# Graph network, two transformer-conv layers: edge slots in eleven chunks of 40 in place of four of 104

**Profiler page.** One profiled execution on the slowest core, in us unless ns is written; L12 is line 12 of the kernel. 1 busy time (PEld: TensorE's weight loads), 2 busy tenths in 40 slices (PEclk: granted clock), 3 DMA queues, 4 the chain that ended last, 5 costly groups with the idle time before them and its releaser, 6 DMA issues. The chain is left out here.

```text
span 3326.1 us, 36087 instructions
## 1 busy us (share of the span) xinstructions
PE 1747.5 (53%) x9674; PEld 1449.9 (44%) x9674; DVE 1828.4 (55%) x4829; ACT 1569.8 (47%) x3049; POOL 2075.0 (62%) x2157
## 2 busy tenths in 40 slices
PE   1255666765566666633333335346656553456554
PEld 1154565655344444423333334335545433346443
DVE  5767687868587777731111115244655642555646
ACT  1154664652399888710000002356667613657655
POOL 2566777770077777747777771777777037777760
PEclk9666766667788888866565657678778866778787
DMA  3532333332322222211121132444444034444430
GB/s 88 109 86 66 78 82 73 85 78 60 107 60 53 54 53 53 54 49 53 53 52 53 52 49 79 133 128 131 129 130 127 15 109 133 129 126 134 129 110 20
DMA packets 176188, 279.84 MB, mean 84 GB/s; under 512 B 52270, under 2 KB 105767, under 8 KB 176001
## 3 DMA queue, kind: packets, MB, share of 16 engines
q0 software_dynamic: 82784, 199.15, 23.3%
q1 hardware_dynamic: 92379, 76.79, 8.7%
q10 hardware_dynamic: 838, 1.60, 0.2%
HBM read 253.00 MB, written 25.19 MB: 84 GB/s over the span
## 5 line engine op out<-in xcount | busy, mean ns | idle before, releaser
L1345 POOL DMA_INDIRECT A<-tab,A x832 | 789.5, 949 | 458.9 <-issue 252.9
L1553 POOL DMA_INDIRECT A<-tab,i x832 | 796.0, 957 | 446.8 <-issue 253.0
L1378 PE MATMUL ps<-A 128*128 128x128 f32 x1664 | 346.8, 393 | 516.1 <-DMA A<-tab,A 510.9
L721 POOL DMA_INDIRECT A<-tab,A x465 | 468.0, 1006 | 221.3 <-issue 138.6
L1378 PEld LDWEIGHTS ps<-A 128*128 128x128 f32 x1664 | 320.2, 295 | 551.7 <-issue 551.7
L1686 DVE TENSOR_TENSOR A<-A,ps 128x1024 f32<-128x1024 f32 x104 | 126.9, 1220 | 482.7 <-DMA A<-tab,i 472.1
L1623 PE MATMUL ps<-A 128*128 x1664 | 277.2, 336 | 153.8 <-ACT A L1573 153.1
L1641 PE MATMUL ps<-A 128*128 128x132 f32 x1664 | 285.0, 340 | 132.7 <-ACT A L1590 110.0
L1641 PEld LDWEIGHTS ps<-A 128*128 128x128 f32 x1664 | 262.6, 244 | 176.0 <-issue 175.6
L1623 PEld LDWEIGHTS ps<-A 128*128 128x128 f32 x1664 | 263.6, 249 | 166.9 <-issue 164.1
L1400 DVE TENSOR_SCALAR A<-iota_row,A 128x128 f32<-128x128 f32 x416 | 88.6, 299 | 432.7 <-PE ps L1378 419.9
(11 more groups left out here) (421 smaller groups left out, 3320.2 us busy)
## 6 DMA issues: line engine op xcount, KB each, us to landing
A<-dl_dram SPq DMA_DIRECT2D x104, 256.0 KB
A<-tab,A POOLq DMA_INDIRECT x1297, 2.5
hid<-dl_dram SPq DMA_DIRECT2D x59, 256.0 KB, 3.4
A<-tab,i POOLq DMA_INDIRECT x832, 2.8
tab<-A SPq DMA_DIRECT2D x5, 768.0 KB, 8.4
A<-tab SPq DMA_DIRECT2D x9, 384.0 KB, 6.4
tab<-A SPq DMA_DIRECT2D x2, 1536.0 KB, 5.9
tab<-A SPq DMA_DIRECT2D x5, 512.0 KB, 7.1
```

Of the source, the lines that this page charges most:

```text
L721: g.indirect_dma_start(out=ring_b[n % NR0][:, k, 0:WA0], out_offset=None, in_=tab0, in_offset=bass.IndirectOffsetOnAxis(ap=i0[:, s:s + 1], ...
L1345: g.indirect_dma_start(out=rows_b[n % 4][:, k, :], out_offset=None, in_=table, in_offset=bass.IndirectOffsetOnAxis(ap=idx[:, s:s + 1], axis=0)
L1378: last = pe.matmul(psf[:, ds(tiles[k], P)], oh_b[n % 2][:, k * P:(k + 1) * P], rows_b[n % 4][:, k, :], start=False, stop=False, skip_group ...
L1553: g.indirect_dma_start(out=rows_b[n % NROW][:, k, :], out_offset=None, in_=tab3, in_offset=bass.IndirectOffsetOnAxis(ap=i3[:, s:s + 1], ax ...
```

**Old kernel.**

- time, median of 3: 3326.21 us (3325.96 to 3327.96)
- profiled execution, its own time: 3327.93 us
- its span: 3326.1 us
- mean granted TensorE clock: 0.728
- GpSimd (POOL) busy: 2075.0 us, 62%
- VectorE (DVE) busy: 1828.4 us, 55%
- TensorE (PE) busy: 1747.5 us, 53%
- ScalarE (ACT) busy: 1569.8 us, 47%
- L3's gathers (L1553), first and last start: 2062.6 and 3231.6 us

**Reference program.**

```python
def _transformer_conv(x, src, dst, Wq, bq, Wk, bk, Wv, bv, Ws, bs):
    q = (x @ Wq + bq).reshape(N, HEADS, CH)      # HEADS 4, CH 32
    k = (x @ Wk + bk).reshape(N, HEADS, CH)
    v = (x @ Wv + bv).reshape(N, HEADS, CH)
    alpha = (q[dst] * k[src]).sum(-1) / jnp.sqrt(jnp.asarray(CH, x.dtype))
    amax = jax.ops.segment_max(alpha, dst, num_segments=N)
    ea = jnp.exp(alpha - amax[dst])
    denom = jax.ops.segment_sum(ea, dst, num_segments=N)
    a = ea / jnp.maximum(denom, 1e-16)[dst]
    out = jax.ops.segment_sum(a[:, :, None] * v[src], dst, num_segments=N)
    out = out.reshape(N, HEADS * CH)
    return out + x @ Ws + bs

h = jax.nn.relu(_transformer_conv(x, src, dst, ...))   # weights 0
h = jax.nn.relu(_transformer_conv(h, src, dst, ...))   # weights 1
```

**Modification.** The 416 slots of the L3 layers are split into chunks of 40 (`RB`), eleven of them (`NB`), the last with 16 slots (2 groups). Groups, gathers, one-hots, matmuls and flushes stay as they are in number and size. The scan over 512 columns with `pen` repeated for each head becomes four scans of 128 columns, one for each head. Value buffers fall from 14 to 9. In L0 the preparation handles eleven chunk columns instead of four; the gathers of the edge rows for it (`R3`) move from the first block to the node stage that follows. `weigh` multiplies by the weights where they lie in PSUM, before and after.

```diff
-RB = 104
-NB = 4
-NS = RB * NB
-assert NS >= ET + NT - 1
 G = 8
+NS = -(-(ET + NT - 1) // G) * G
+RB = 40
+NB = -(-NS // RB)
+NSP = RB * NB
...
-        pen_f = sb("pen_f", [RB, NB, H, P], BF16)
-        pen_b = sb("pen_b", [RB, NB, H, P], BF16)
+        pen_f = sb("pen_f", [RB, NB, P], BF16)
+        pen_b = sb("pen_b", [RB, NB, P], BF16)
...
-                g.wait_ge(s_te, 2)
-                for b in range(NB):
-                    g.indirect_dma_start(out=R3[0:RB, b].rearrange("p q e -> p (q e)"), out_offset=None, in_=edge_tab[:, :],
-                                         in_offset=bass.IndirectOffsetOnAxis(ap=te_i[0:RB, b:b + 1], axis=0)
-                                         ).then_inc(s_R3, 16)
-                g.wait_ge(s_R3, 16 * NB)
+                g.wait_ge(s_R0, 16 * NB0)
...
+        def l0_prep_pool(g):
+            for b in range(NB):
+                g.indirect_dma_start(out=R3[0:RB, b].rearrange("p q e -> p (q e)"), out_offset=None, in_=edge_tab[:, :],
+                                     in_offset=bass.IndirectOffsetOnAxis(ap=te_i[0:RB, b:b + 1], axis=0)
+                                     ).then_inc(s_R3, 16)
+            g.wait_ge(s_R3, 16 * NB)
...
                     def later_slots():
-                        do(v.tensor_copy(A2[0:RB, 2048:4096], A2[0:RB, 8192:10240].bitcast(I32)))
...
-                        v.memset(pen_f[:, :, :, 0:1], -BIG)
-                        v.memset(pen_b[:, :, :, P - 1:P], -BIG)
-                        do(v.tensor_tensor(TMP[0:RB, :, 0:P - 1], Kr[:, :, 1:P], Kr[:, :, 0:P - 1], ALU.is_equal))
-                        for h in range(H):
-                            v.tensor_scalar(pen_f[:, :, h, 1:P], TMP[0:RB, :, 0:P - 1], -1.0, BIG, ALU.add, ALU.mult)
-                            ins = v.tensor_scalar(pen_b[:, :, h, 0:P - 1], TMP[0:RB, :, 0:P - 1], -1.0, BIG, ALU.add, ALU.mult)
-                        do(ins)
+                        v.memset(pen_f[:, :, 0:1], -BIG)
+                        v.memset(pen_b[:, :, P - 1:P], -BIG)
+                        do(equal(pen_f[:, :, 1:P], Kr[:, :, 1:P], Kr[:, :, 0:P - 1], TMP[0:RB, :, 0:P - 1]))
+                        do(v.tensor_copy(pen_b[:, :, 0:P - 1], pen_f[:, :, 1:P]))
...
                     first_slots()
+                    v.wait_ge(s_R3, 16 * NB)
+                    do(v.tensor_copy(Rf[0:RB], R3[0:RB]))
                     first_chains()
                     later_slots()
...
         GC = RB // G
-        NG = NB * GC
-        NROW, NVAL = 4, 14
+        NG = NS // G
+        NROW, NVAL = 4, 9
...
-                        do(v.tensor_tensor_scan(dst[:, ::st], pen_c[:, ::st], src[:, ::st], -BIG, ALU.add, ALU.max))
+
+                        def runs():
+                            for h in range(H):
+                                ins = v.tensor_tensor_scan(heads(dst)[:, h, ::st], pen[:, c, ::st], heads(src)[:, h, ::st], -BIG,
+                                                           ALU.add, ALU.max)
+                            do(ins)
+
+                        runs()
...
                     for c in range(NB + 1):
                         if c:
-                            v.load(base_regs, baseI[0:1, (c - 1) * GC:c * GC])
+                            here = min(GC, NG - (c - 1) * GC)
+                            v.load(base_regs[0:here], baseI[0:1, (c - 1) * GC:(c - 1) * GC + here])
...
                         for j in range(GC):
                             m, n = (c - 1) * GC + j, c * GC + j
-                            if c:
+                            if 0 <= m < NG:
                                 weigh(m)
-                                if j:
-                                    flush(m - 1, bases[j - 1])
-                            if c < NB:
+                            if j and 0 < m <= NG:
+                                flush(m - 1, bases[j - 1])
+                            if n < NG:
                                 scores(n)
```

More of the change, by code:

```diff
@@ L39 @@
 EREST = E - (ET - 1) * P
-RB = 104
-NB = 4
-NS = RB * NB
-assert NS >= ET + NT - 1
 G = 8
-NI = NS // (2 * G)
-assert NI * 2 * G == NS
+NS = -(-(ET + NT - 1) // G) * G
+RB = 40
+NB = -(-NS // RB)
+NSP = RB * NB
 XW = H * P
@@ L125, in build @@
         edge_tab = dram("edge_tab", [ET, 4 * P], I32)
-        dl_dram = dram("dl_dram", [NS * P], BF16)
+        dl_dram = dram("dl_dram", [NSP * P], BF16)
         dl0_dram = dram("dl0_dram", [NS0 * P], BF16)
@@ L158, in build @@
         baseI = sb("baseI", [1, NS // G], I32)
-        pen_f = sb("pen_f", [RB, NB, H, P], BF16)
-        pen_b = sb("pen_b", [RB, NB, H, P], BF16)
+        pen_f = sb("pen_f", [RB, NB, P], BF16)
+        pen_b = sb("pen_b", [RB, NB, P], BF16)
         pcar_f = sb("pcar_f", [RB, NB, 1])
         pcar_b = sb("pcar_b", [RB, NB, 1])
-        pch_f = sb("pch_f", [H, NS])
-        pch_b = sb("pch_b", [H, NS])
+        pch_f = sb("pch_f", [H, NSP])
+        pch_b = sb("pch_b", [H, NSP])
         x = sb("x", [P, NT, D])
@@ L188, in build @@
         R3 = A2[:, 8192:8192 + NB * 512].bitcast(I32).rearrange("p (b q e) -> p b q e", b=NB, q=4)
-        tn128, tnc, tnc0, tn42, SEAM = PR[:, 0:4], PR[:, 4:8], PR[:, 8:20], PR[:, 20:32], PR[:, 32:44]
+        tn128, tnc, tnc0, tn42, SEAM = PR[:, 68:68 + NB], PR[:, 80:80 + NB], PR[:, 8:20], PR[:, 20:32], PR[:, 32:44]
         CIf, CIb, DIF, FAC = PR[:, 44:48], PR[:, 48:52], PR[:, 52:56], PR[:, 56:60]
@@ L201, in build @@
         sval0, sval = A1[:, 4112:4112 + NB0], A1[:, 4128:4128 + NB]
-        te0, te = A1[:, 4136:4136 + NB0], A1[:, 4152:4152 + NB]
-        te0_i, te_i = A1[:, 4160:4160 + NB0].bitcast(I32), A1[:, 4176:4176 + NB].bitcast(I32)
+        te0, te = A1[:, 4140:4140 + NB0], A1[:, 4152:4152 + NB]
+        te0_i, te_i = A1[:, 4164:4164 + NB0].bitcast(I32), SMI[:, 208:208 + NB]
         rows1 = [A1[0:1, 4200 + NS0 * k:4200 + NS0 * (k + 1)] for k in range(4)]
@@ L393, in _ @@
                 do(v.tensor_copy(offI0, off))
-                v.wait_ge(s_R3, 16 * NB)
+        def l0_prep_pool(g):
[4 more added lines that the diff above has]
+            g.wait_ge(s_R3, 16 * NB)
         hT = A3[:, 0:NT * P].rearrange("p (t n) -> p t n", t=NT)
@@ L427, in node_stage @@
         def node_stage(tag, prods, norm=True, prep_v=None, prep_pe=None, prep_sp=None, table_sp=None,
-                       after_v=None, have=False):
+                       after_v=None, have=False, prep_pool=None):
             s_c, s_var, s_std, s_h, s_ht, s_htc, s_w, s_wd, s_mm, s_st, s_pw, s_pwc = (
@@ L452, in node_stage, with _ @@
             with nc.Block() as block:
+                if prep_pool:
+                    @block.gpsimd
+                    def _(g):
+                        prep_pool(g)
                 @block.sync
@@ L635, in build @@
         Rf = A2[:, 2048:2048 + NB * 512].rearrange("p (b q e) -> p b q e", b=NB, q=4)
[L636 to L639, removed]
+        DL, I1f = (A3[:, 1408 * k:1408 * (k + 1)].rearrange("p (b e) -> p b e", b=NB) for k in range(2))
+        VAL, TMP = (A2[:, 9700 + 1408 * k:11108 + 1408 * k].rearrange("p (b e) -> p b e", b=NB) for k in range(2))
+        DLB = A2[:, 14280:14984].bitcast(BF16).rearrange("p (b e) -> p b e", b=NB)
         KK0 = A2[:, 1536:1632].rearrange("p (a b h) -> p a b h", a=2, b=NB0)
[L641 to L646, removed]
+        KK = A2[:, 1632:1720].rearrange("p (a b h) -> p a b h", a=2, b=NB)
+        PL = A2[:, 1720:1808].rearrange("p (a b h) -> p a b h", a=2, b=NB)
+        Kr = A2[0:RB, 0:1408].rearrange("p (b e) -> p b e", b=NB)
+        LO, HI = A2[:, 2048:2464].bitcast(I32), A2[:, 2464:2880].bitcast(I32)
+        HIf, VT = A2[:, 2880:3296], A2[:, 3296:3712]
+        tf, tb = A2[0:1, 3712:4128], A2[0:1, 4128:4128 + NS // G]
+        tg, th = A2[0:1, 4200:4616], A2[0:1, 4616:5032]
+        KL, KF, KT = A2[:, 5100:5101 + NSP], A2[:, 5600:5601 + NSP], A2[0:H, 6100:6100 + NSP]
         QUANT = [DL, Rf[:, :, 1, :], I1f]
@@ L829, in _ @@
                     for b in range(NB):
-                        last = pe.transpose(ps[0:RB, SCR, 16 + b * H:16 + (b + 1) * H],
+                        last = pe.transpose(ps[0:RB, SCR, (NB + b) * H:(NB + b + 1) * H],
                                             KF[0:H, 1 + b * RB:1 + (b + 1) * RB], ident[0:H, 0:H])
@@ L931, in first_slots @@
                     def first_slots():
-                        key, dl, t2 = (A2[0:RW0, o:o + NB0 * P].rearrange("p (b e) -> p b e", b=NB0) for o in (0, 10240, 11776))
+                        key = A2[0:RW0, 0:NB0 * P].rearrange("p (b e) -> p b e", b=NB0)
+                        dl, t2 = (A3[0:RW0, o:o + NB0 * P].rearrange("p (b e) -> p b e", b=NB0) for o in (0, 1536))
                         do(v.tensor_copy(key, R0[0:RW0, :, 0, :]))
@@ L949, in first_chains @@
                     def first_chains():
-                        KLc, KFc, kt = A2[0:H, 4608:4608 + NS0 + 1], A2[0:H, 5120:5120 + NS0 + 1], A2[0:H, 5632:5632 + NS0]
```

(84 more changed lines are left out.)

**Predicted.** GpSimd's row gathers pace each layer, so only the tail behind the last one can shorten: -30 us there, +10 lag, +10 preparation make -10; with less lag -17, the likeliest. Predicted 3309 us, range 3288 to 3338.

**Effect.** The edit saved 0.93% of the run time.

| | before | after |
|---|---|---|
| time, median of 4 | 3327.09 us (3325.96 to 3330.68) | 3297.27 us (3294.66 to 3301.48) |
| ratio | | 0.9907, 95% interval 0.9893 to 0.9921 |
| span of the profiled execution | 3326.1 us | 3292.8 us |
| mean granted TensorE clock | 0.728 | 0.727 |

The account below looks back on a forecast made before the run.

Parts of the forecast that it names:

- GpSimd's gathers set the pace and stay as they are: Transformer-conv layers: 832 row gathers, some 1.26 us a slot, about 524 us for a layer's 52 groups, left alone by the change.
- The end of a layer is the chain of the last two scans: After the last landing: the chunk before still has its scan, then the last scan follows; some 15 us a layer saved.
- The terms inside those 55 us: Layer tail: scan gap 22.9 us, then 6.8 each; three groups at 3.5, some 3 us drain, then 31.6 us.
- No slack in a chunk of five groups: ScalarE per chunk: 22.9 + 4 x 6.8 = 50.1 us, almost exactly what GpSimd takes for five groups.
- lag of some 5 us a layer: End of each layer: lag of 2 to 8 us may reach it, taking 5 us a layer off the saving.
- Scans by head cost 1 us a chunk: Chunk scans: four fixed costs in place of one add some 1 us; narrower copies give some back.
- Preparation costs 10 us more in the first layer: First layer: 11 x 128 instead of 4 x 128 elements per partition on VectorE, more transposes, an estimated 10 us later.
- The sum: Whole kernel: -30 + 10 for lag + 10 for preparation = -10 us.
- less lag: Whole kernel: with less lag than the sum allows, -17 us, taken as the likeliest.
- The strongest way to a slower kernel: Catch-up groups at 7.8 us, half the chunks 54 us, GpSimd stalls some 20 us a layer; about 3350 us; slower 0.20.

**Why the prediction was right, and where its sizes were off.**

The forecast was 3309 us, 17 us less than before, in a range of 3288 to 3338; measured were 3297.27 us, 29.8 us less (ratio 0.9907). The direction and the mechanism held, the size was too small. The main cause of the gain is the work left behind the last gather of each transformer-conv layer: the groups whose weights aren't known until the last two scans are over. The stretch from the last gather to the normalisation fell from 73.5 to 55.6 us and from 73.7 to 58.2 us, 33.4 us in all. It is shown, not only argued: with chunks of 104 slots (and their 14 value buffers) put back and all else of the change kept, the stretches were 74.0 and 74.1 us and the kernel took 3327.09 us.

- *GpSimd's gathers set the pace and stay as they are.* Right: 523.4 us a layer before, 521.8 after, for the same 416 gathers. The step from gather to gather was 1.25 to 1.26 us in every kernel that ran, and 1.32 us only where the scans were run twice and buffers were lacking. The page "DMA: Bandwidth & Descriptors" of the Trainium skill, section "SWDGE vs HWDGE vs iDMA", has software on GpSimd compute the descriptors of the DMAs that it issues. The trace fits that, though it can't show what GpSimd computes: a gather cost GpSimd 0.953 us and 0.30 us of issue, against 0.957 and 0.30 us before the change, while VectorE's work grew from 1828.4 to 1978.4 us.
- *The end of a layer is the chain of the last two scans, not only the last chunk.* Right, and the part that a quick look would miss. I put the time from the last landing to the last flush at 55 us, where it was 70.3 us. With 2.8 us from issue to landing it measured 52.6 and 55.2 us (55.6 and 58.2 from the last gather's start to the normalisation). With chunks of 80 slots, where the last chunk has the same two groups but the one before has ten, the kernel took 3330.56 us and gained nothing. With chunks of 48 (last chunk four groups, six before) the stretches were 52.5 and 49.5 us and the time 3289.95 us.
- *The terms inside those 55 us.* They came close partly by luck, since two errors offset each other. Between the copy of the last values and the last scan I counted three groups of 3.5 us and 3 us to drain, 13.5 us; it was four groups and 18.7 and 20.3 us, the later flushes 4.1 us apart. For the last scan and its two groups I took 31.6 us from a row that starts at a copy and so also holds the scoring of a group; it was 27.0 and 26.8 us.
- *No slack in a chunk of five groups: 50.1 us of ScalarE against 50 us of gathers, so lag of some 5 us a layer reaches the end.* The first half held; the lag is the term that was mis-sized most. A scan's gap was 22.1 us in the middle, after 22.9 before; with 104-slot chunks put back and the scans by head kept it was 23.3 us, so the narrower operations give back more than the scans by head take. A chunk then costs 22.1 + 4 x 6.8 = 49.3 us against 50.2 us of gathers, and ScalarE waited 0.2 to 0.8 us for rows at the end of nearly every chunk in layer one: no lag builds up from chunk to chunk. I expected 30 us less behind the last gathers and gave 10 back for lag; it was 33.4 us less. How near the edge it is showed when the scans were run twice: 5.6 us more of scan a chunk, a chunk of 54.7 us, 93.7 us more in the whole kernel, where two last scans of each layer alone would have cost some 22.
- *Scans by head cost 1 us a chunk.* Too much: four scans of 128 columns take 1.36 us, one of 512 took 1.22, so four sets add 0.56 us.
- *Preparation costs 10 us more in the first layer.* The work was sized well, its effect wasn't. With four chunk columns put back VectorE reached the end of the preparation at 157.8 us, with eleven at 167.0, 9.2 us later (159.8 before the change). But with four columns L3 began at 2068.2 us and with eleven at 2066.3, so no delay of L3 by this work is shown; against the kernel before it began 3.7 us later. I had taken 221.3 us of idle time against 138.6 of issue as a sign that the gather stream of the first layer stalls; 60.0 of it is the wait before the very first gather and only 22.6 us are stalls within it, so the row said less than I read into it.
- *The sum.* It came to -10 us, and I set -17 as likeliest for "less lag", a step that wasn't worked out. The sum lacked 23.3 us against the profiles (-33.3 us): 13.4 behind the last gathers (20 expected with the lag, 33.4 measured), 6.3 in the preparation and 3.6 in the gathers and the stretch between the layers.
- *The strongest way to a slower kernel, 7.8 us a catch-up group at TensorE's lower clock.* It didn't happen: after a scan the groups followed every 6.8 us, paced by ScalarE, whose rows follow each other without idle time. TensorE's two matmul sets of a group did stretch, from 4.1 to 5.7 us after the scan at 2521 us, and even so fit into the 6.8 us. Between 2200 and 2500 us the granted clock was 0.77 after and 0.80 before. Where TensorE had been nearly idle during the last scan, the lower level shows: 0.50 from 2629 to 2639 us, with 16 matmuls in 3.88 us, against 1.96 us at 1.00 from 2609 to 2617 us.

**What to carry to other kernels.**

In a pipeline where results wait for a pass over the whole chunk, the end costs what is left of the last two chunks, and smaller chunks shorten it only if both are small. Nor is the smallest last chunk the best one: with six and four groups the end was shorter than with five and two. Reckon the other bound at once: the pass's own time and the catch-up of a chunk must fit into the time in which the pacing engine brings the chunk (here 49.3 us into 50.2), since just beyond that the cost is paid in every chunk, not once. Before a row of idle time is taken as a sign of stalls, subtract issue and the wait for the very first start.

**What the runs showed of the hardware.**

The mean duration of an instruction in a row of like ones isn't its cost. The groups of the changed kernel list the 128-column scans with a mean of 0.399 us, while busy time over count is 60.3/176 = 0.34 us. Four in a row take 1.36 us and eight 2.76, so each further one costs 0.35 us; so the times of neighbours overlap by some 0.05 us. With 104 in place of 40 partitions four in a row took 1.37 to 1.42 us. "VectorE: DVE Perf Modes" of the Trainium skill, section "The TRN2 errata", has operations on SBUF pay a fixed extra latency for each instruction; its table has 58 cycles at 0.96 GHz, 0.06 us. The trace agrees for scans back to back: (1.36 - 1.22)/3 = 0.05 us for each of three instructions more over the same 512 columns.
